# Splitting the expert activations on ScalarE, and another order of the first loads

**Profiler page.** One profiled execution on the slowest core, in us unless ns is written; L12 is line 12 of the kernel. 1 busy time (PEld: TensorE's weight loads), 2 busy tenths in 40 slices (PEclk: granted clock), 3 DMA queues, 4 the chain that ended last, 5 costly groups with the idle time before them and its releaser, 6 DMA issues.

```text
span 230.4 us, 4165 instructions
## 1 busy us (share of the span) xinstructions
PE 192.1 (83%) x1254; PEld 181.6 (79%) x1254; DVE 182.9 (79%) x449; ACT 110.7 (48%) x248; POOL 102.6 (45%) x135
## 2 busy tenths in 40 slices
PE   1669895989893134799999999999999999999890
PEld 1459674879893022799999999999999999999790
DVE  1916997699967884589698798996997968969794
ACT  0065642544556301185683864856837748442300
POOL 3692999999418448044030057600477102314000
PEclk9958998899998555599999999999999999999996
DMA  6961596120002204992641813918219300174505
GB/s 204 381 252 39 137 357 201 29 63 0 0 3 91 92 6 111 364 391 87 248 160 26 340 38 108 356 73 289 95 59 349 144 0 0 51 229 183 182 3 182
DMA packets 12928, 34.12 MB, mean 148 GB/s; under 512 B 1805, under 2 KB 6960, under 8 KB 10864
## 3 DMA queue, kind: packets, MB, share of 16 engines
q1 hardware_dynamic: 10464, 28.89, 35.3%
q0 software_dynamic: 1808, 4.46, 6.5%
q10 hardware_dynamic: 640, 0.57, 0.7%
HBM read 26.81 MB, written 7.56 MB: 149 GB/s over the span
## 4 chain that ended last, share of the span: by engine, by line
PE 63%; DVE 10%; DMA 10%; POOL 8%; issue 4%; SPq 2%; ACT 0%; POOLq 0%; DVEq 0%; ACTq 0%
PE bank L674 9%; PE bank L677 8%; PE bank L671 8%; PE bank L690 8%; PE bank L691 8%; PE bank L692 8%; PE bank L567 7%; DMA toep<-padded_kernels 6%; DMA padded_kernels<-kern_sb 3%; POOL ctxT L468 2%; POOL w_raw L425 2%; PE bank L634 2%; POOL kv_space L425 2%; PE bank L710 2%; DVE x_sb L1118 1%
## 5 line engine op out<-in xcount | busy, mean ns | idle before, releaser
L822 ACT ACTIVATE hid<-bank,consts_sb 128x320 f32<-128x320 f32 x64 | 33.9, 529 | 42.3 <-PE bank L677 40.8
L477 POOL DMA_INDIRECT picks_dram<-kv_space,target_row x18 | 20.7, 1149 | 69.7 <-DVE kv_space L1105 69.1
L671 PE MATMUL bank<-in_hi,w_hi 128*128 128x320 f32 x128 | 42.4, 331 | 0.4 <-ACT in_hi L817 0.4
L674 PE MATMUL bank<-in_lo,w_hi 128*128 128x320 f32 x128 | 40.4, 315 | 1.7 <-DVE in_lo L1090 1.7
L677 PE MATMUL bank<-in_hi,w_lo 128*128 128x320 f32 x128 | 40.2, 314 | 0.0
L690 PE MATMUL bank<-hid_hi,w_hi 128*128 128x320 f32 x128 | 39.6, 310 | 0.0
L692 PE MATMUL bank<-hid_hi,w_lo 128*128 128x320 f32 x128 | 39.6, 309 | 0.0
L691 PE MATMUL bank<-hid_lo,w_hi 128*128 128x320 f32 x128 | 39.6, 309 | 0.0
L810 ACT CAST w_hi<-w_raw 128x512 fp32r<-128x512 f32 x64 | 36.0, 619 | 0.0
L1096 DVE CAST hid_hi<-hid 128x320 fp32r<-128x320 f32 x64 | 22.7, 354 | 16.8 <-ACT hid L822 16.6
L1098 DVE TENSOR_TENSOR hid_lo<-hid,hid_hi 128x320 fp32r<-128x320 f32 x64 | 31.5, 493 | 2.2
(11 more groups left out here) (137 smaller groups left out, 338.7 us busy)
## 6 DMA issues: line engine op xcount, KB each, us to landing
w_raw<-in_w SPq DMA_DIRECT2D x16, 1024.0 KB, 6.9
picks_dram<-zeros SPq DMA_DIRECT2D x3, 1024.0 KB, 8.9
toep<-padded_kernels SPq DMA_DIRECT2D x12, 128.0 KB, 2.9
x_sb<-in_x SPq DMA_DIRECT2D x2, 512.0 KB, 4.4
tokens_dram<-xn_sb SPq DMA_DIRECT2D x2, 512.0 KB, 2.6
xn_sb<-picks_dram SPq DMA_DIRECT2D x4, 256.0 KB, 4.7
attnT<-picks_dram SPq DMA_DIRECT2D x4, 256.0 KB, 6.0
ctxT<-picks_dram SPq DMA_DIRECT2D x4, 256.0 KB, 4.0
```

What stands on the lines that cost most here:

```text
L671: pe.matmul(bankc, hi, in_hi[a][:, k, :], start=(k == 0), stop=False)
L674: pe.matmul(bankc, hi, in_lo[a][:, k, :], start=False, stop=False)
L822: nc.scalar.activation(hid[c % 2][:], up_bank[c % 2][:, 0:CAP], ACT.Relu, bias=biasT[:, bass.ds(CH * n + c, 1)]).then_inc(hid_ready, 1)
```

**Timings so far.**

| what | before |
|---|---|
| median of 3 runs | 231.86 us (231.44 to 235.73) |
| profiled execution, its time and its span | 232.12 us, 230.4 us |
| busy: TensorE, VectorE, ScalarE, GpSimd | 192.1, 182.9, 110.7, 102.6 us |
| chain that ended last: TensorE, VectorE, DMA, GpSimd | 63%, 10%, 10%, 8% |
| mean granted TensorE clock | 0.918 |
| activation of a chunk on ScalarE (`hid`) | 64 of 529 ns |
| copy to the high part on VectorE (`hid_hi`) | 64 of 354 ns |
| low part on VectorE (`hid_lo`) | 64 of 493 ns |
| cast of a weight piece on ScalarE (`w_hi`) | 64 instructions, 36.0 us busy |

**Task.**

```python
# x, ctx: (8, 128, 256); 16 heads of 8 channels; L = 256
kv  = einsum('bhil,bhjl->bijhl', ctx, ctx)              # 64 products a head and batch
y   = irfft(rfft(kv, 2L) * rfft(ssm_kernel, 2L))[..., :L] + kv * D
att = einsum('bijhl,bhil->bjhl', y, layernorm(x))
x   = x + tanh(g_xattn) * att
t   = layernorm(x)                                      # 1024 tokens of 256
gates = softmax(t @ gating_w); top 2 of 8, normalized; capacity 320 an expert
h     = maximum(buf @ w1 + b1, 0)                       # (8, 320, 1024)
out_e = h @ w2 + b2                                     # (8, 320, 256)
x = x + tanh(g_ffn) * (out_e of each token's experts, weighted)
```

**Modification.** Three things change. At the start, the queues of SyncE and ScalarE trade their work: SyncE issues the taps, the store of the padded taps and the first four Toeplitz loads; ScalarE issues the loads of x, of the context and of the constants. SyncE then waits until those four Toeplitz tiles have landed before it issues the first expert's weights. TensorE gets 16 and 10 transposes of the identity, into a bank that is not yet in use, ahead of its waits for the two groups of normalized queries. In the experts, ScalarE reads each `up` bank twice: it writes the high part of the activation as fp32r, then the full activation as fp32; VectorE no longer copies the high part and only subtracts.

```diff
+        WARM = (16, 10)
...
         @block.sync
         def _(sp):
-            for q in range(2):
-                part = slice(q * GB, (q + 1) * GB)
-                sp.dma_start(x_sb[:, part, :], x[:, part, :]).then_inc(x_loaded[q], 16)
-            sp.dma_start(ctxT[:, 0], ctx[:, 0]).then_inc(ctx_loaded[0], 16)
-            sp.dma_start(ctxT[:, 1:], ctx[:, 1:]).then_inc(ctx_loaded[1], 16)
-            sp.dma_start(consts_sb[:], consts).then_inc(consts_loaded, 16)
+            sp.dma_start(kern_sb[:], taps).then_inc(kern_loaded, 16)
+            sp.wait_ge(kern_padded, 1)
+            sp.dma_start(padded, kern_sb[:, 0:ROW]).then_inc(kern_in_dram, 16)
+            sp.wait_ge(kern_in_dram, 16)
+            for i in range(HEAD_RING):
+                load_toeplitz(sp, 0, i)
...
+            for i in range(HEAD_RING):
+                sp.wait_ge(toep_loaded[i], 16)
             load_weights(0, 0)
             reload_toeplitz(1)
...
             place_x(range(GB))
+
+            def keep_warm(times):
+
+                for n in range(times):
+                    pe.transpose(conv_bank[0][:, (n % 4) * P:(n % 4 + 1) * P], ident[:], ident[:])
+
             use = 0
             for b0 in (0, GB):
+                keep_warm(WARM[b0 // GB])
                 pe.wait_ge(q_ready, b0 + GB)
...
         @block.scalar
         def _(act):
-            act.dma_start(kern_sb[:], taps).then_inc(kern_loaded, 16)
-            act.wait_ge(kern_padded, 1)
-
-            act.dma_start(padded, kern_sb[:, 0:ROW]).then_inc(kern_in_dram, 16)
-            act.wait_ge(kern_in_dram, 16)
-            for i in range(HEAD_RING):
-                load_toeplitz(act, 0, i)
+            for q in range(2):
+                part = slice(q * GB, (q + 1) * GB)
+                act.dma_start(x_sb[:, part, :], x[:, part, :]).then_inc(x_loaded[q], 16)
+            act.dma_start(ctxT[:, 0], ctx[:, 0]).then_inc(ctx_loaded[0], 16)
+            act.dma_start(ctxT[:, 1:], ctx[:, 1:]).then_inc(ctx_loaded[1], 16)
+            act.dma_start(consts_sb[:], consts).then_inc(consts_loaded, 16)
...
             def hidden(n, c):
+                bias_of = biasT[:, bass.ds(CH * n + c, 1)]
                 act.wait_ge(up_done, CH * n + c + 1)
+                wait_for(act, down_done, CH * n + c - HR + 1)
                 wait_for(act, hid_lo_ready, CH * n + c - 1)
-                nc.scalar.activation(hid[c % 2][:], up_bank[c % 2][:, 0:CAP], ACT.Relu,
-                                     bias=biasT[:, bass.ds(CH * n + c, 1)]).then_inc(hid_ready, 1)
+                nc.scalar.activation(hid_hi[c % HR][:], up_bank[c % 2][:, 0:CAP], ACT.Relu, bias=bias_of
+                                     ).then_inc(hid_hi_ready, 1)
+                nc.scalar.activation(hid[c % 2][:], up_bank[c % 2][:, 0:CAP], ACT.Relu, bias=bias_of
+                                     ).then_inc(hid_ready, 1)
...
             def hidden_split(n, c):
                 dve.wait_ge(hid_ready, CH * n + c + 1)
                 wait_for(dve, down_done, CH * n + c - HR + 1)
-                nc.vector.tensor_copy(hid_hi[c % HR][:], hid[c % 2][:]).then_inc(hid_hi_ready, 1)
-                dve.wait_ge(hid_hi_ready, CH * n + c + 1)
                 nc.vector.tensor_tensor(hid_lo[c % HR][:], hid[c % 2][:], hid_hi[c % HR][:].bitcast(F32),
                                         ALU.subtract).then_inc(hid_lo_ready, 1)
```

**Outcome.** New time over old: 0.987, so faster.

The kernel after takes 229.91 us (median of 20 runs, 228.52 to 232.52) against 232.92 us before (20 runs beside them): a ratio of 0.987, with a 95% interval of 0.9839 to 0.99. That is 3.0 us (0.013 x 232.92), between 2.3 and 3.8 by the interval. The ratio and its interval leave out the runs that were over 1.5% above the fastest of their kernel (5 of 20 after, 4 of 20 before); the medians keep all. In the two profiled executions the span falls from 230.4 to 228.3 us, by 2.1.

The account below looks back on a forecast made before the run. Bounds: small transfers, then the second turns, at the start; GpSimd in the attention; TensorE in the experts. Gains of 1.8 and 1 us, 2.4 of 2.8 kept, experts 0: 231.9 - 2.4 = 229.5 us, range 227.0 to 232.3.

Parts of the forecast that it names:

- Nothing gained or lost in the experts: Experts: TensorE sets the time, so taking the 354 ns copy off VectorE counts 0.
- about 38 of 40 us: Experts, 140 to 180 us: ScalarE's busy time rises from 26.59 to about 38, with at most 529 ns more per chunk.
- the fear of 236 us: Casting chunks of the experts: ScalarE falls behind TensorE, about 0.8 us in each of eight experts; kernel about 236 us.
- The small transfers land by about 12 us: Start: with 2 MB of weights held back, the padded taps' store and Toeplitz loads should land by about 12 us.
- The second turns: Start, before the convolution: the second pair of turns, 1.97 us long at clock 0.50, takes about 1 us with fillers.
- the convolution starts near 13.5 us: Start: the convolution begins near 13.5 us instead of 15.31, a gain of 1.8 us.
- The full clock is worth another 1 us in the first heads: Start of the convolution: its first heads run at TensorE's full clock, priced at another 1 us.
- 2.4 of 2.8 us are kept: After the start: GpSimd moves forward with the first results; late weights meeting the next Toeplitz loads leave 2.4 of 2.8 us.

**Why the prediction was right.**

The prediction was 229.5 us, 2.4 us faster than the 231.9 taken for before; measured were 229.91 and 3.0 us. That the times lie within 0.4 us is in part luck: the kernel before was taken about 1 us too low (231.9 from three runs, 232.92 from 20) and the gain 0.6 us too small, and the two errors offset each other. The mechanism holds without that. The main cause is the first 25 us: the convolution begins 1.6 us earlier (15.31 to 13.67 on TensorE) and its first 24 matmuls take 4.09 us instead of 5.70, so that GpSimd, which sets the pace of most of the attention, gets to its first multiplication of results at 18.53 us instead of 21.78. The new order of loads takes away the wait for the Toeplitz tiles, and the fillers bring TensorE to the turns and the convolution at its full clock. With this start alone the kernel took 229.78 us, ratio 0.9825 (0.974 to 0.991); with the experts' part alone it took as long as before, ratio 0.9998 (0.9948 to 1.0048).

Step by step:

- **Nothing gained or lost in the experts.** Right. TensorE was expected to stay the limit, and is busy 40.00 of 40 us from 140 to 180 us before, after, and with the experts' part alone; from the first matmul of the second expert to the last one the three take 108.17, 108.15 and 108.16 us. ScalarE was expected at about 38 of 40 us and came to 35.04, since two activations in a row start 0.42 us apart and overlap, where the sum counted 529 ns for each. ScalarE's timeline of the kernel after, in the chunks in which it also casts weights:

```profile
145.23 0.53 ACT L834 ACTIVATE hid_hi<-bank,consts_sb 128x320 fp32r<-128x320 f32 x1
145.65 0.52 ACT L836 ACTIVATE hid<-bank,consts_sb 128x320 f32<-128x320 f32 x1
146.06 1.14 ACT L820 CAST w_hi<-w_raw 128x512 fp32r<-128x512 f32 x2
147.09 0.54 ACT L834 ACTIVATE hid_hi<-bank,consts_sb 128x320 fp32r<-128x320 f32 x1
```

The activations at 145.23 and 145.65 and the casts behind them fill 1.86 us up to the next activation at 147.09, with no idle time on ScalarE. TensorE's twelve matmuls of such a chunk take 1.76 us (145.81 to 147.57, and on to 149.33), so ScalarE does fall behind, by 0.1 us in each of these two chunks, where the fear of 236 us counted 0.8 us an expert. TensorE, which needs a bank two chunks later only, shows no idle time, and by 151.17 ScalarE waits for it again.

- **The small transfers land by about 12 us.** Mis-sized. The Toeplitz loads were issued at 9.36 us and the last had landed by 13.85, so up to 1.85 us later than said. The loads themselves did get faster, from a median of 5.0 us each to 3.0. But the store of the padded taps still took 5.3 us (6.3 before), although it is 24 KB, with the 2 MB of x and context beside it on the other queue; whether it would be shorter without them was not tried. Before, it was the other way round: the tiles went through ScalarE's queue while the weights went through SyncE's, and were slow all the same. The Trainium skill says why: on its page "DMA: Bandwidth & Descriptors", in "Issuing engines are not separate DMA queues", transfers of all issuing engines run on the same 16 DMA engines and interleave. The traces agree, with those 5.0 us against 3.0, and 3.5 with the weights issued right behind the tiles. The error cost nothing, since the convolution starts behind the turns, with no wait for the tiles in its row.

- **The second turns (the transposes of the last four batches of queries) take about 1 us with fillers, and the convolution starts near 13.5 us.** Right: 1.04 us and 13.67. With the old order of loads and the fillers, TensorE was ready at 13.35 and waited for the tiles until 15.29; without the fillers and with the new order it began at 14.16. Each part alone brings GpSimd forward, by 1.5 us (20.25) and 2.0 us (19.76), both together by 3.25.

- **The full clock is worth another 1 us in the first heads.** Right in kind, too small: 1.6 us (5.70 - 4.09). The stretch from 12 to 18 us has a granted clock of 1.00 (2.4 GHz) after and 0.50 (1.2 GHz) before, and before, TensorE had stood idle for 1.75 us ahead of the first turns and 0.97 us ahead of the second. The Trainium skill, on its page "TensorE: Matmul & The Clock Gate", in "What's actually happening", gives an idle TensorE half its clock, 1.2 GHz for 2.4; the trace agrees with the level, 0.50, though no wait since its first matmuls was longer than these two.

- **2.4 of 2.8 us are kept, because the late weights meet the next Toeplitz loads.** The size is near, the reason is not borne out. At the first multiplication 3.25 us are gained, not 2.8, and the median of the kernel moved by 3.0. The collision is there: the first tile of the next four, issued at 15.83 behind the weights, took 5.7 us to land, where the same tile took 2.8 before. It sets nothing, as the convolution with that tile begins at 22.60 and waits for GpSimd, not for the tile:

```profile
22.60 2.30 PE L578 MATMUL bank<-kv_space,toep 128*128 128x256 f32 x12 [0.46 <-POOL kv_space L429]
```

With the weights issued 2.2 us earlier (11.69 against 13.85) the kernel takes 229.91 us as well.

What the fillers add on top of the new order of loads can't be told from the times: with them the ratio to before is 0.987 (0.9839 to 0.99), without them 0.9879 (0.9826 to 0.9931), though they bring GpSimd's first multiplication forward by 1.2 us. Two things stand against that gain, each seen in single executions only. The clock can fall to half after a later wait: in the profiled execution of the change it did so at the start of the attention's last group, behind a wait of 1.53 us, where 12 matmuls took 3.87 us instead of 2.21 and TensorE itself sets the pace; with the start alone they took 2.21. And the first expert starts at half clock in each of these traces and is freed from it sooner or later, after 3.1 us of matmuls in the kernel after and 5.7 in the one with more fillers: with eight more fillers in each of two groups the slow matmuls of the last group were gone and the attention ended 0.8 us earlier, but in that execution the first expert stayed slow for longer, and the kernel took 230.09 us in the median of six runs, no less than without them. Whether one of these regularly takes back what the fillers give remains open.

**What to carry to other kernels.**

When a chain of small dependent transfers stands at the head of a kernel, put it ahead of the bulk loads that nobody needs yet, and then ask what the next limit is: here it was TensorE's own clock, and the two remedies met at the same instruction. Taking work off an engine that no one waits for, and giving it to one that has room, moved no time here, though VectorE's busy time fell by 7 of 40 us. A gain at the start was carried on here through the engine that sets the pace of the next stage, so follow one of its instructions (here GpSimd's first multiplication) through every variant before looking at the total.

**What the runs showed of the hardware.**

The time at which the full clock returns in the first expert is not tied to when its work begins. In the kernel after, back-to-back matmuls began at 91.69 us and the first with the short time (0.31 us for 0.47) came at 94.78; with more fillers they began at 90.88, 0.8 us earlier, and the first short one came at 96.56, 1.8 us later. In the eight traces of this case the slow matmuls lasted between 3.1 us (before and after) and about 6 us; with the experts' part alone the granted clock was still 0.50 from 98 to 100 us. Differences of a microsecond between two single executions of these kernels can come from that alone, so their medians over several runs were compared.

Fillers are not always free: the sixteen ahead of the first turns took 2.25 us in the kernel after and 3.14 us with more fillers, and as they stand in TensorE's queue, the first turns began at 10.83 and 11.59 us, against 10.34 without fillers. With the old order of loads they took 1.91 us, and the first turns began at 10.19, no later than in the kernel before (10.26).
